# Score banks in attention from two to three, feed-forward banks from three to two

**Profiler page.** How to read it: one execution, slowest core, us unless ns; L and a number is a source line. 1 busy time by engine, 2 the same in 40 slices (tenths; PEclk the granted TensorE clock), 3 DMA queues, 4 the chain that set the end, 5 groups by cost and what they waited for, 6 DMA issues and landing times. The chain is left out here.

```text
span 4761.8 us, 45393 instructions; the slowest of 8 cores (4757.7 to 4761.8 us)
## 1 busy us (share of the span) xinstructions
PE 3852.2 (81%) x16784; PEld 1581.6 (33%) x16784; DVE 1236.3 (26%) x2311; ACT 1256.5 (26%) x2945; POOL 48.5 (1%) x66
## 2 busy tenths in 40 slices
PE   1568999999999952778877887736799999999998
PEld 0123444444444410222232222212244444444443
DVE  2342112222222235111221112233311222222222
ACT  1101111111111111556545565411011111111111
POOL 0000000000000000000000000000000000000000
PEclk9789999999999965656566556657899999999999
DMA  6002222222222100100001000020122222222211
GB/s 142 0 0 36 36 36 36 36 36 36 36 36 36 18 0 0 18 1 1 1 1 18 1 1 1 8 46 0 26 38 43 37 31 33 32 35 34 34 19 71
DMA packets 55268, 124.61 MB, mean 26 GB/s; under 512 B 1808, under 2 KB 1808, under 8 KB 53008
## 3 DMA queue, kind: packets, MB, share of 16 engines
q0 software_dynamic: 52144, 104.86, 14.4%
q1 hardware_dynamic: 2912, 16.85, 1.1%
HBM read 218.18 MB, written 8.39 MB: 48 GB/s over the span
## 5 line engine op out<-in xcount | busy, mean ns | idle before, releaser
L564 ACT ACTIVATE ar_h<-ps_a,b1hf 128x512 bf16<-128x512 f32 x288 | 197.9, 687 | 2074.3 <-PE ps_a L554 2074.3
L740 PE MATMUL s<-ar_h 64*128 64x512 bf16 x1024 | 555.0, 567 | 175.5 <-ACT ar_w L751 82.3
L588 PE MATMUL ps_c<-ar_h,ar_w 128*128 128x512 bf16 x2304 | 553.3, 383 | 172.8 <-DVE ar_ln L426 87.8
L608 DVE TENSOR_TENSOR x_sb<-x_sb,ps_c 128x512 f32<-128x512 f32 x264 | 181.5, 687 | 1626.0 <-PE ps_c L588 1626.0
L588 PE MATMUL ps_d<-ar_h,ar_w 128*128 128x512 bf16 x2304 | 547.0, 380 | 0.0
L554 PE MATMUL ps_a<-ar_b,ar_w 128*128 128x512 bf16 x1536 | 366.0, 381 | 86.4 <-DVE ar_b L526 86.4
L751 ACT ACTIVATE ar_w<-s 128x512 bf16<-128x512 f32 x512 | 301.4, 594 | 321.8 <-PE s L740 318.5
L588 PEld LDWEIGHTS ps_c<-ar_h,ar_w 128*128 128x128 bf16 x2304 | 220.3, 98 | 479.2 <-issue 233.9
L554 PE MATMUL ps_b<-ar_b,ar_w 128*128 128x512 bf16 x1536 | 365.3, 381 | 0.0
L588 PE MATMUL ps_f<-ar_h,ar_w 128*128 128x512 bf16 x1536 | 362.9, 379 | 0.0
L588 PEld LDWEIGHTS ps_d<-ar_h,ar_w 128*128 128x128 bf16 x2304 | 226.3, 98 | 275.2 <-issue 6.2
(11 more groups left out here) (173 smaller groups left out, 3088.9 us busy)
## 6 DMA issues: line engine op xcount, KB each, us to landing
ar_w<-w1c POOLq DMA_DIRECT2D x24, 2048.0 KB, 18.2
ar_w<-w2c POOLq DMA_DIRECT2D x24, 2048.0 KB, 29.1
x_sb<-x SPq DMA_DIRECT2D x1, 8192.0 KB, 38.8
y<-x_sb SPq DMA_DIRECT2D x8, 1024.0 KB, 9.7
ar_w<-wqt POOLq DMA_DIRECT2D x1, 2048.0 KB, 17.3
ar_w<-wut POOLq DMA_DIRECT2D x1, 2048.0 KB, 16.6
b1hf<-b1h SPq DMA_DIRECT2D x1, 48.0 KB, 40.4
bq_sb<-bqc SPq DMA_DIRECT2D x1, 4.0 KB, 41.9
```

The lines of the kernel that those rows point to most:

```text
L564: s.activation(ar_h[:, _hc * TS:(_hc + 1) * TS], _pst[:, :], AF.Relu, bias=b1hf[:, _sup * 8 + _hc:_sup * 8 + _hc + 1], scale=0.5).then_inc ...
L588: ins = t.matmul(_pst[:, :], w2blk(_slot, _hc, _dc), ar_h[:, _hc * TS:(_hc + 1) * TS], start=(_hc == 0), stop=(_hc == NKC - 1))
L608: v.tensor_add(xsl, xsl, _pst[:, :]).then_inc(S[DVE], 1)
L740: t.matmul(_sr[:, :], qq_ap(_pa, _h), ar_h[_h:_h + 64, _q4 * TS:(_q4 + 1) * TS], start=True, stop=True).then_inc(S[MM], 1)
```

**Old kernel.**

| what | value |
|---|---|
| time, median of 2 runs | 4763.44 us (4763.08 to 4763.81) |
| the profiled execution's own time | 4763.36 us |
| its span, slowest core | 4761.8 us |
| TensorE matmul busy | 3852.2 us (81%) |
| ScalarE busy | 1256.5 us (26%) |
| VectorE busy | 1236.3 us (26%) |
| mean granted TensorE clock | 0.844 |

**Task.**

```python
x = x + 0.5 * ffn(layernorm(x))
x = x + attn(layernorm(x))
x = x + 0.5 * ffn(layernorm(x))

def attn(x):                       # 16 heads; keys and values are the queries
    q = x @ wq.T + bq
    qh = q.reshape(16, b, s, 64)   # a plain reshape: heads mix positions
    scores = qh @ qh.T / sqrt(1024)
    out = softmax(scores) @ qh
    return out.reshape(b, s, 1024) @ wu.T + bu

def ffn(x):                        # shared expert and top-1 of two routed ones
    h = relu(masked @ w1 + b1);  routed = sum over experts of (h @ w2 + b2)
    return routed + relu(x @ sw1 + sb1) @ sw2 + sb2    # hidden size 4096 each
```

**Patch.** The third bank of both rotations in the feed-forward segments is dropped (`ps_e` and `ps_f` are no longer allocated). In attention the score matmuls from the 17th of a block on rotate over three banks; the third is `ps_t`, which also holds the transposes of a block and the reciprocal row sums, so waits on those are added, and the token of the last exp of each bank is kept in `sreg_last`.

```diff
-            mm1_banks = (ps_a, ps_b, ps_e)
-            mm2_banks = (ps_c, ps_d, ps_f)
-            ps1_free = [0, 0, 0]
-            ps2_free = [0, 0, 0]
+            ps1_free = [0, 0]
+            ps2_free = [0, 0]
...
-                    pst = mm1_banks[hc % 3]
-                    sch.wait("tensor", ACTs, ps1_free[hc % 3])
+                    pst = (ps_a, ps_b)[hc % 2]
+                    sch.wait("tensor", ACTs, ps1_free[hc % 2])
...
-                    pst = mm2_banks[dc % 3]
-                    sch.wait("tensor", DVE, max(ps2_free[dc % 3], mm2_extra))
+                    pst = (ps_c, ps_d)[dc % 2]
+                    sch.wait("tensor", DVE, max(ps2_free[dc % 2], mm2_extra))
...
-            sregs = (s0, s1)
+            sregs3 = (s0, s1, ps_t[:, :].bitcast(F32))
...
@@ transposes
                 sch.wait("tensor", ACTs, state["trz_evac"])
+                sch.wait("tensor", ACTs, state["sreg_last"].get(2, 0))
...
@@ sc_row
-                    sreg = sregs[qi % 2]
+                    ridx = qi % 2 if qi < 16 else (qi - 16) % 3
+                    sreg = sregs3[ridx]
                     sch.wait("tensor", DVE, state["stage_tok"][i])
-                    sch.wait("tensor", ACTs,
-                             max(state["exp_tok"].get((i, a, q4 - 2), 0),
-                                 state["exp_tok"].get((i, a - 1, q4 + 2), 0)))
+                    sch.wait("tensor", ACTs, state["sreg_last"].get(ridx, 0))
+                    if ridx == 2:
+                        sch.wait("tensor", ACTs, state["trz_evac"])
+                        sch.wait("tensor", DVE, state["qT_tok"][i])
...
                     state["exp_tok"][(i, a, q4)] = sch.bump(ACTs, 1)
+                    state["sreg_last"][ridx] = state["exp_tok"][(i, a, q4)]
```

More of the change, by code:

```diff
@@ L502, in emit_ln, with emit_ffn @@
             return ln_tok, mask_tok
-        def emit_ffn(xwait_dve, wst, ps_d, ps_w, ps_w2, ps_e, ps_f):
+        def emit_ffn(xwait_dve, wst, ps_d, ps_w, ps_w2):
             ext = {"bc_wait": 0}
@@ L569, in do_mm1 @@
                     h_relu_tok[hc] = sch.bump(ACTs, 1)
-                    ps1_free[hc % 3] = h_relu_tok[hc]
+                    ps1_free[hc % 2] = h_relu_tok[hc]
                 prev_mm1[0] = sch.val(MM)
@@ L610, in do_mm2 @@
                     stt_tok[dc][st] = sch.bump(DVE, 1)
-                    ps2_free[dc % 3] = stt_tok[dc][st]
+                    ps2_free[dc % 2] = stt_tok[dc][st]
                     if pending_lnm:
@@ L635, in emit_ffn @@
                 gf[st]()
-            ps2_free[0] = ps2_free[1] = ps2_free[2] = sch.val(DVE)
+            ps2_free[0] = ps2_free[1] = sch.val(DVE)
             wst["sup_last_mm"][0] = sch.val(MM)
@@ L676, in emit_attn @@
                 "u_last": 0,
+                "sreg_last": {},
             }
@@ L683, in staging @@
                     ps = stg[b4 % 2]
-                    sch.wait("tensor", ACTs,
-                             state["exp_tok"].get((i - 1, 15, 2 + b4 % 2), 0))
+                    sch.wait("tensor", ACTs, state["sreg_last"].get(b4 % 2, 0))
                     sch.wait("tensor", DVE, max(q_ready, act_prev))
@@ L971, in build @@
                  nc.psum_tensor("ps_w1", [1, TS], F32) as ps_w1, \
-                 nc.psum_tensor("ps_v1", [1, TS], F32) as ps_v1, \
-                 nc.psum_tensor("ps_e1", [128, TS], F32) as ps_e1, \
-                 nc.psum_tensor("ps_f1", [128, TS], F32) as ps_f1:
+                 nc.psum_tensor("ps_v1", [1, TS], F32) as ps_v1:
                 for s0 in range(2):
@@ L985, in build @@
                 wst1["issue_next"] = issue_next_ffn1
-                xw, _, ffn1_mm = emit_ffn(0, wst1, ps_d1, ps_w1, ps_v1, ps_e1, ps_f1)
+                xw, _, ffn1_mm = emit_ffn(0, wst1, ps_d1, ps_w1, ps_v1)
                 if doa:
@@ L1015, in build @@
                  nc.psum_tensor("ps_w2", [1, TS], F32) as ps_w2, \
-                 nc.psum_tensor("ps_v2", [1, TS], F32) as ps_v2, \
-                 nc.psum_tensor("ps_e2", [128, TS], F32) as ps_e2, \
-                 nc.psum_tensor("ps_f2", [128, TS], F32) as ps_f2:
+                 nc.psum_tensor("ps_v2", [1, TS], F32) as ps_v2:
                 if wst2["w1"][0] is None:
@@ L1031, in build @@
                 wst2["issue_next"] = issue_next_ffn2
-                _, xtok, _ = emit_ffn(xw, wst2, ps_d2, ps_w2, ps_v2, ps_e2, ps_f2)
+                _, xtok, _ = emit_ffn(xw, wst2, ps_d2, ps_w2, ps_v2)
         for dc in range(NKC):
```

**Outcome.** The edit saved 2.6% of the run time.

The changed kernel takes 4638.2 us against 4763.9 us before (medians of all executions), a ratio of 0.9735 with a 95% interval from 0.9724 to 0.9746.

A forecast was written before the change was run, and what follows sets the result against it. TensorE was taken to pace feed-forward, and a TensorE-ScalarE bank loop the attention scores. Attention savings of 98 and 16 us, 114 together, gave about 4650; 15 us for the clock gave 4635 us, range 4575 to 4672.

The forecast's parts named there:

- The bank's round trip: Attention rows without other work: three banks let ScalarE run without gaps, a row falling from 3.02 to 2.36 us, 0.66 saved.
- A row with a projection block: Attention: the fourth score waits for the first exp, not the second, so the block starts earlier, about 0.59 us saved.
- Rows with strip work: Attention, four rows per query block: 0.5 us each, an estimate between nothing and the plain row's gain.
- The sum by blocks: Attention score rows: 7.0 us per query block, 98 us over 14; 16 us more from two blocks without tail work.
- Feed-forward on two banks: Both feed-forward stages: eviction ends about 0.77 us before the group reusing the bank starts, so two banks should cost nothing.
- The step that failed: Attention projection rows: denser rows may get the full granted clock back, counted as 15 us more.
- The way to the other side: Strip and projection rows give nothing, TensorE's in-order work filling the time: about 53 us off, 4710; within 2% had 0.17.

**Why the prediction was right, and the one term that failed.**

The kernel went from 4763.9 to 4638.2 us; 4635 was forecast. The main cause is the third bank for the score matmuls of attention: with the score rows put back on two banks and everything else as changed, the kernel took 4762.3 us (ratio to before 1.000), and with the third score bank and the waits that it needs as the only change it took 4634.8 us (ratio 0.9735, that of the whole change).

- *The bank's round trip set the pace.* The prediction said that with two banks a score matmul waits until the exp before last has emptied its bank, that a round trip of 1.51 us gives one exp per 0.755 us, and that with three banks ScalarE's own 0.59 us per exp would take over. So it was: ScalarE is shown without a gap over 16 exps, whose ends are 0.578 us apart. TensorE is not what sets this pace, since scores that wait for nothing start 0.40 to 0.43 us apart at the same clock. Four rows without tail work fell from 11.69 to 8.97 us in one block, and over the 14 blocks with a tail by 0.68 us a row, where 0.66 was forecast; with the bank in those rows alone they took 8.98 us.
- *A row with a projection block starts the block one exp earlier.* Forecast 0.59 us a row; it fell from 4.45 to 3.87 us, 0.58. The row is not gapless: TensorE is taken by the projection for 1.82 us, and three banks hold only three scores for ScalarE meanwhile.
- *Rows with strip work, 0.5 us a row by estimate.* Over the 14 blocks the four rows fell from 12.38 to 10.01 us, 0.59 each. The estimate was low by 5 us in all. Part of it may be the clock: of these rows' 173 us about 27 were at the upper level before, and about 37 of 140 after. No run separates the two.
- *The sum by blocks.* Forecast 7.0 us for a block with a tail (the output work of the block before, done in pieces between its score rows) and 8 for the two without; measured 7.4 (103.3 us over 14) and 8.6 (17.2 us over 2). That is 120.5 us instead of 114.
- *Feed-forward on two banks costs nothing.* The eviction ends 0.76 us before the bank is written again. With the feed-forward banks at two and the score banks at two the ratio to before was 1.000 (0.9987 to 1.0013); with three score banks it was 0.9735 whether feed-forward had two banks or three.
- *The step that failed: 15 us for a higher clock in the projection rows.* No run shows this term. The granted clock there is 0.50 before and after, though TensorE is shown busy for 98% of that stretch instead of 90%. In its place the rows gave 6.5 us more than forecast, and 6.5 us came outside them: 4.0 in the value matmuls, of which 1 stretch in 14 took 7.9 us or more instead of 5, and 2.5 in the staging of the query blocks, of which 3 in 16 took 6.1 us or more instead of 7. Some 25 us more of the run lay at the upper clock level (an estimate from spans and mean clocks), but not in the rows where the prediction looked for them. That the total came out within 4 us is luck: these two made up for 13 of the missing 15 us.
- *The way to the other side*, that in-order work in the strip and projection rows eats the gain there, did not happen: those rows saved 0.58 to 0.59 us each.

In rows 8 to 15 the lower clock did not come from too few banks. With two banks TensorE stops for 0.35 to 0.50 us behind every pair of scores, and with three no such stop is shown in the rows that have them; the clock in rows 8 to 15 is 0.50 in both. The Trainium skill, page "TensorE: Matmul & The Clock Gate", section "A second HAM failure mode: psum-queue depth-cycling", says of another kernel that cycling through PSUM banks left short idle times that made the clock swing and cost throughput. These rows show another road: 70.4 us came back in rows 8 to 15 of the 14 blocks with a tail, and 17.2 us in the two blocks without, all of it at 0.50 in both kernels.

The same kernels show that a saving is not always kept. With rows 0 to 2 on three banks as well, those rows fell from 8.65 to 6.65 us, 32 us over 16 blocks as forecast, but the kernel gained only some 18 us over the changed one, to 4619.4 us: the value matmuls behind the rows took 10.0 us more, since in 11 of 14 blocks rather than 1 they stayed longer at the lower clock. What decides when the clock rises there was not settled.

**What to carry to other kernels.**

Where two engines hand results over through banks in a loop, divide the bank's round trip by the number of banks and compare that with the slower engine's own step: here 1.51 us over two banks is 0.755, over three 0.50, against a step of 0.58, so a third bank pays. By the same sum a fourth would bring nothing in the rows without other work; that was not run. Do the sum for every loop of the kernel: the feed-forward groups, 1.73 us each with an eviction of 0.69 us, never needed their third bank, and the time was the same without it. A scratch bank that is idle in part of the stage can serve as the extra one, with waits on its other users, as the bank of the transposes did here.

Where a sum has several terms, look behind a total that came out well. Here one term was worth nothing and two others made up for it, which only the sum by stages shows.

**What the runs showed of the hardware.**

In a gapless row of exps, each followed by the read of its accumulated sum, neither the shown duration nor the distance of the starts is ScalarE's pace. The exps are shown with 0.60 to 0.71 us each and start 0.571 us apart; they end 0.578 us apart, and the score matmuls that wait for them follow at 0.578 us.

The granted clock rises at different places in the same work. In the 14 stretches of value matmuls behind score rows 0 to 2, TensorE is busy throughout, and they take 6.9 to 8.5 us, at a mean clock of 0.82 (6.96 us) down to 0.67 (8.47 us). Long ones, of 7.9 us or more, are 5 of 14 before and 1 of 14 after the change. They are 11 of 14 with rows 0 to 2 on three banks too, and 10 of 14 with three banks in rows 12 to 15 alone. A shorter stage ahead of them can so go with a longer one here, and a part of the saving is lost.
